# Which steps of cross-attention VectorE takes over from ScalarE, in the first two units

**Profiler page.** The page is one execution under the profiler, slowest core; times in us unless marked ns, Lnnn a source line. Parts: engine busy times, 40 slices in busy tenths (PEclk is TensorE's granted clock), DMA queues, the critical chain, the costliest instruction groups (busy, mean ns, idle before and its releaser), DMA issues.

```text
span 923.7 us, 15321 instructions
## 1 busy us (share of the span) xinstructions
PE 857.5 (93%) x5873; PEld 199.2 (22%) x5873; DVE 765.8 (83%) x1019; ACT 804.5 (87%) x893; POOL 89.6 (10%) x155
## 2 busy tenths in 40 slices
PE   6888889999999999999999999999999999999996
PEld 3622211111211111111112211111111111113442
DVE  6988776495699999999996499999999999864866
ACT  4687959999999999999998999999999999993322
POOL 4812021000000000000000000000000000000000
PEclk9978969999999999999999999999999999999999
DMA  7844152451132223331311022323233233313040
GB/s 259 120 110 110 29 124 86 193 163 46 45 97 61 89 76 103 97 85 64 104 61 41 26 102 60 105 75 108 75 90 83 82 93 90 121 36 97 0 126 23
DMA packets 25995, 82.16 MB, mean 89 GB/s; under 512 B 7689, under 2 KB 12153, under 8 KB 23821
## 3 DMA queue, kind: packets, MB, share of 16 engines
q0 software_dynamic: 10544, 45.21, 17.5%
q1 hardware_dynamic: 14366, 32.52, 12.7%
q10 hardware_dynamic: 1008, 3.41, 1.0%
HBM read 67.97 MB, written 11.38 MB: 86 GB/s over the span
## 4 chain that ended last, share of the span: by engine, by line
PE 52%; ACT 21%; DVE 16%; issue 8%; DMA 2%; POOL 1%; ACTq 0%; SPq 0%; DVEq 0%; POOLq 0%
PE ps L321 23%; ACT ring L349 20%; PE ps L292 17%; PE ps L1226 5%; DVE lane L365 3%; PE ps L1262 2%; DVE region_q L356 2%; DMA region_q<-sscr_self 1%; PE ps L684 1%; DVE bound_queries L365 1%; DVE ring L376 1%; DVE lane L363 1%; DVE region_q L360 1%; DVE region_q L359 1%; POOL region_q L558 1%
## 5 line engine op out<-in xcount | busy, mean ns | idle before, releaser
L349 ACT ACTIVATE ring<-ps 128x1024 f32<-128x1024 f32 (+1 forms) x823 | 758.8, 1049 | 31.3 <-PE ps L292 30.5
L321 PE MATMUL ps<-ring,vx_cross 128*9 128x512 f32 x2972 | 390.4, 597 | 0.0
L292 PE MATMUL ps<-region_q,region_k 52*128 52x512 bf16 x1600 | 281.9, 387 | 32.7 <-ACT ring L349 13.5
L292 PEld LDWEIGHTS ps<-region_q,region_k 52*128 52x128 bf16 x1600 | 67.1, 93 | 441.5 <-ACT ring L349 396.1
L365 DVE SCALAR_TENSOR_TENSOR lane<-lane,region_q 128x1024 f32<-128x1024 f32 x114 | 139.6, 1225 | 3.9
L356 DVE TENSOR_SCALAR region_q<-ps 128x1024 int32<-128x1024 f32 x57 | 69.6, 1221 | 36.3 <-PE ps L292 36.1
L365 DVE SCALAR_TENSOR_TENSOR bound_queries<-bound_queries,region_q 128x1024 f32<-128x1024 f32 x57 | 69.8, 1225 | 2.0
L321 PEld LDWEIGHTS ps<-ring,vx_cross 128*9 128x9 f32 x2972 | 44.4, 88 | 107.9 <-issue 85.5
L1346 ACT ACTIVATE ring<-ps 128x512 f32<-128x512 f32 (+1 forms) x28 | 16.7, 597 | 57.3 <-PE ps L1226 57.3
L321 PE MATMUL ps<-ring,vx_self 128*9 128x512 f32 (+3 forms) x384 | 44.3, 552 | 9.1 <-DVE ring L376 6.5
L1226 PE MATMUL ps<-xT,region_m 128*128 128x512 f32 (+1 forms) x112 | 52.6, 595 | 0.0
(11 more groups left out here) (219 smaller groups left out, 564.5 us busy)
## 6 DMA issues: line engine op xcount, KB each, us to landing
kst_self<-in_mask POOLq DMA_DIRECT2D x32, 400.5 KB, 4.3
yn<-in_mask POOLq DMA_DIRECT2D x24, 400.5 KB, 4.3
region_k<-kscr_cross SPq DMA_DIRECT2D x30, 300.0 KB
region_k<-kscr_cross SPq DMA_DIRECT2D x30, 200.0 KB
kscr_cross<-region_k POOLq DMA_DIRECT2D x24, 204.0 KB, 3.3
kTscr<-region_m POOLq DMA_DIRECT2D x1, 3264.0 KB, 10.2
region_m<-in_mask POOLq DMA_DIRECT2D x1, 3202.0 KB, 21.7
yn<-in_mask POOLq DMA_DIRECT2D x8, 398.5 KB, 3.6
```

Of the source, the lines that this page charges most:

```text
L292: last = pe.matmul(ps[:, 2 * (k % SLOTS) + a, at:at + m], key_stack(n, step.unit, step.pair, rows, kt), qs[rows, step.pair, q0:q0 + m], st ...
L321: ins = pe.matmul(ps[row:row + VW, pl.banks[step.unit], q0 - step.x * BANK:BANK], held, weights, start=kt == 0 if pl.causal else k == firs ...
L349: act.activation(out, banks, ACT.Exp).then_inc(sem(n + "_exped"), 1)
```

**Starting point.**

- median of 3 runs: 922.09 us (921.42 to 922.38)
- the profiled execution: 925.51 us, span 923.7 us
- PE busy: 857.5 us (93%)
- ACT busy: 804.5 us (87%)
- DVE busy: 765.8 us (83%)
- exponentials on ACT (line 349): 823, 758.8 us busy
- exponentials on DVE (line 356 begins one): 57
- chain that ended last: PE 52%, ACT 21%, DVE 16%, issue 8%

**Task.**

```
scores  = einsum('bhqd,bhkd->bhqk', q, k) / sqrt(8) + mask * -1e9   # 16 heads, 1024 x 6404
weights = softmax(scores)
ctx     = einsum('bhqk,bhkd->bhqd', weights, v)
```

**Modification.** Unit 0 lends four steps (8, 18, 30, 41) in place of two (10, 28). The four lent steps of unit 1 go from 2, 13, 24, 35 to 4, 14, 25, 36. In VectorE's program the first lent step of unit 0 is still followed by the bias sums and the mask counts, and then by all other lent steps of the unit. The order of the context tiles within a unit follows the positions; the sum over all tiles is the same. A batch of two lent steps is multiplied by the values 19 steps after its second.

```diff
-SHARED_AT = {0: (10, 28), 1: (2, 13, 24, 35), 2: (33, 44), 7: (4, 15, 28, 38), ...
+SHARED_AT = {0: (8, 18, 30, 41), 1: (4, 14, 25, 36), 2: (33, 44), 7: (4, 15, 28, 38), ...
...
             dve.tensor_reduce(goods[:, 1:2], mku[:, :], AX.X, ALU.add).then_inc(sem("goods_summed"), 1)
-            exponential_dve(dve, ch, CROSS, lent(0)[1])
+            for k in lent(0)[1:]:
+                exponential_dve(dve, ch, CROSS, k)
```

More of the change, by code:

```diff
@@ L59 @@
 EVENLY = (3, 16, 28, 41)
-SHARED_AT = {0: (10, 28), 1: (2, 13, 24, 35), 2: (33, 44), 7: (4, 15, 28, 38), 8: (9, 48), 9: (7, 20, 31, 42), 15: (6, 17, 28)}
+SHARED_AT = {0: (8, 18, 30, 41), 1: (4, 14, 25, 36), 2: (33, 44), 7: (4, 15, 28, 38), 8: (9, 48), 9: (7, 20, 31, 42), 15: (6, 17, 28)}
 FIRST_TILES = 25
```

**Predicted.** The prediction took ScalarE's exponentials to bound the kernel where the change acts. Its terms, +1.35 - 0.75 + 0.5, summed to +1.1 us (+0.12%), giving 923.1 us, between 920.8 and 925.2 us.

**Outcome.** Change in run time: +0.29%.

Timed in 22 runs each on shared chips, the changed kernel takes 923.46 us (median) and the kernel before 921.22 us. The ratio is 1.0029, 95% interval 1.0019 to 1.0039: the change makes the kernel slower by about 0.3%, which is some 2.7 us. (The ratios in this document are those recorded for runs of both kernels; they are not the quotient of two medians. The medians differ by 2.24 us.)

What follows compares the result with a forecast made beforehand.

Steps and rivals of the forecast that it cites:

- a late VectorE: Unit 0, new step 18: VectorE comes almost 4 us after its scores and empties its banks at 153.8, delaying step 21.
- the way to a faster kernel: Step 18: TensorE's slack and steps already scored absorb the late take, most of two saved steps arrives; 920.5 us, faster 0.12.
- The direct term: Unit 0, step 21: ScalarE begins it 1.35 us later than 152.85, although already spared step 18; +1.35 us.
- the 0.5 us for what follows: Behind the stall: TensorE late with its sums, and unit 1's last VectorE step, now 36, holding its eviction back; +0.5 us.
- its chance of slower: Whole kernel: slower by over 0.2%, if the stall lowers TensorE's clock as well; chance 0.27.
- The gain left over: Between step 21 and the second unit's end: one step left to gain, 0.6 to 0.9 us, entered as -0.75 us.
- two more VectorE steps: Steps given to VectorE each save ScalarE 0.92 us, less what TensorE cannot follow; two: 1.85 us at most, about 1.4 in practice.
- the other two moved positions have room, 11 to 13 steps each: Moved VectorE steps other than the late one: 11 to 13 steps of room each, no loss entered.

**Why the prediction had the right side and less than half the size.**

The kernel was forecast at 923.1 us, slower by 1.1 us for a late VectorE, and most likely within 0.2% of before. It took 923.46 us, inside the range of 920.8 to 925.2 us. That the two times lie 0.4 us apart is in part luck: the forecast started from 922.09 us, the median of three runs, and the kernel before has a median of 921.22 us over 22. The ratio of 1.0029 (1.0019 to 1.0039) is about 2.7 us, more than twice the loss forecast and beyond the 0.2%; a loss of that size had a chance of 0.27.

**The main cause, as forecast: VectorE comes late to the new step 18 of unit 0.** Between its steps 8 and 18 VectorE has 8.9 us of its own step and 2.4 us of bias and mask work to do, in the time in which the other engines go on ten steps. It took step 18 at 147.09 us, 3.4 us after the scores stood ready; the scores of step 21, which need the same two banks, waited 1.90 us, and ScalarE 1.86 us. With the bias work moved to unit 2 and every position kept, the kernel goes from 1.0029 to 0.9996 of the time of before. Its stretch "from mark to mark", from the exponential of the left-over context rows (line 677) in unit 0 to the one in unit 2, becomes 2.86 us shorter, 1.86 and 0.77 us of them as waits of ScalarE. With two VectorE steps as before, but at 8 and 18 in place of 10 and 28, so that nothing is saved, it is at 1.0041. The Trainium skill has the length of VectorE's instructions (VectorE: DVE Perf Modes, on the TRN2 errata): an fp32 tensor_tensor of N elements takes (N + 151) / 0.96 ns, which makes 1224 ns for 1024 as an estimate. The trace agrees, with 1224 ns for the tensor_tensor of that size in line 376; the six slow ones of VectorE's eight instructions per step, which are other operations of the same size, take 1.22 to 1.23 us.

The forecast named as the way to a faster kernel that steps already scored would absorb the late take. They did not: with three slots only steps 19 and 20 could be scored while step 18 stood in its banks, and ScalarE ran out of them.

**The direct term came out near.** The forecast said that ScalarE would begin step 21 1.35 us later than before, one spared step already counted. Measured from the left-over exponential, it began 148.86 - 136.12 = 12.74 us in place of 152.85 - 142.11 = 10.74 us, 2.00 us later; less 0.92 us for step 8, which is spared ahead of that mark, 1.08 us.

**The term that failed most was the 0.5 us for what follows.** It covered TensorE's return from the stall and the eviction of unit 1. For the first, ScalarE's wait of 0.77 us is there in the changed kernel and in none in which step 18 is taken in time. (Its wait of 0.26 us at the same place is also in the kernels with the bias work moved away, so it does not belong to the stall.) The second, measured by changing only unit 1, is 1.10 us (ratio 1.0013); with the bias work in unit 2, taking the last step back from 36 to 35 gave 0.84 us. Together that is 1.6 to 1.9 us, three to four times the estimate. The forecast had TensorE's clock only as a possibility behind its chance of slower, and the 0.77 us can be worked out from it. In the changed kernel the granted clock falls to 0.50, that is 1.2 of 2.4 GHz, just behind the stall (windows of time: stretch, length, busy us and count of PE, PEld, DVE, ACT and POOL, granted clock, DMA share, GB/s):

```profile
144.00:148.00 4.00, 2.32 (x20) 0.31 (x12) 3.76 (x9) 2.99 (x4) 0.00 (x0) 1.00 0.43 122
148.00:150.00 2.00, 1.63 (x10) 0.32 (x10) 1.90 (x4) 1.03 (x1) 0.00 (x0) 1.00 0.00 0
150.00:152.00 2.00, 2.00 (x12) 0.13 (x8) 1.97 (x2) 1.86 (x2) 0.00 (x0) 0.50 0.19 51
152.00:154.00 2.00, 2.00 (x16) 0.26 (x12) 1.93 (x3) 1.23 (x3) 0.00 (x0) 0.65 0.35 109
```

The eight value matmuls ahead of the scores that ScalarE waited 0.77 us for took 1.89 us there in place of 1.05 us, 0.84 us longer, which is more than the wait. No run has the stall without the fall of the clock, so this share is worked out and not measured by itself.

**The gain left over was put too high.** For one more step taken from ScalarE behind step 21 the prediction took 0.75 us off. The kernel with the bias work in unit 2 and unit 1's last step at 35 has that exponential less, and nothing late, and is 0.08 us longer from mark to mark than the kernel before: nothing of that step arrives. ScalarE's exponentials lie further apart instead: with the bias work in unit 2, the 39 from 148.21 us on took 36.39 us, 0.933 us each, where the kernel before has 52 in 48.07 us, 0.924 us each. The forecast took ScalarE as the bound there, but TensorE is busy for 33.96 of the 36 us from 154 to 190 us in the kernel before, and for 34.04 of the 36 us from 148 to 184 us with the bias work in unit 2. A TensorE with so little left over fits the missing gain; no run tested it.

With no gain behind step 21 the sum is 1.08 + 0.77 + 0.84 to 1.10 = 2.7 to 3.0 us, against 2.7 us by the ratio and 3.78 - 0.92 = 2.9 us by the traces. The estimate that two more VectorE steps bring at most 1.85 and in practice 1.4 us was also high: with nothing late, so that both saved steps stand free, the trace shows 0.92 us for step 8 less 0.08 us, and the ratio of 0.9994 (0.9979 to 1.0009) cannot be told from no gain.

The forecast also wrote that "the other two moved positions have room, 11 to 13 steps each". Three others moved, to 4, 14 and 25 of unit 1, and between 4 and 14 there are ten steps, with the eviction of unit 0 among them. In the changed kernel VectorE took step 14 of unit 1 at 187.53 us with no idle time before it, but no longer wait of ScalarE followed. With the bias work done just behind step 41 of unit 0 one did, of 0.52 us.

**What to carry to other kernels.**

An engine that is lent work has a schedule of its own: add up, in program order, what it does between two handed-over steps, and compare with the time in which the others reach the second. Here VectorE took step 8 at 135.80 us and TensorE had scored step 18 by 143.7 us, so 8.9 + 2.4 = 11.3 us of work stood against 7.9 us. The three slots gave little slack: TensorE was ready for the scores of step 21 at 148.37 - 1.90 = 146.47 us, so VectorE's first instruction of 1.22 us had to begin by about 145.3 us, 1.6 us after the scores of step 18. Look for a place where the lent engine waits anyway (9.5 us for the last values of unit 1 here) and put the side work there before adding steps; and when a last step of a batch moves by one, look for what was timed to come right behind it.

**What the runs showed of the hardware that was not expected.**

TensorE's granted clock fell behind one stall of 1.90 us in the changed kernel. The changed kernel's windows stand above; these are those of the kernel with the bias work in unit 2, in the same columns:

```profile
144.00:148.00 4.00, 3.85 (x30) 0.62 (x22) 3.90 (x5) 3.94 (x5) 0.04 (x1) 1.00 0.44 125
...
150.00:152.00 2.00, 2.00 (x20) 0.31 (x12) 1.97 (x2) 2.00 (x4) 0.00 (x0) 1.00 0.25 51
```

In the changed kernel it was busy 2.32 us of the four from 144 to 148 and ran at half clock around 151; in the other it was busy 3.85 us of the four and kept the whole clock. The same fall stands at the same place in the two other runs in which step 18 was taken late (0.50 from 150 to 152 us in both: unit 0 alone changed, and two steps at 8 and 18) and in none of the five kernels in which it was not, the kernel before among them. While it lasted, the eight value matmuls of the changed kernel took 1.89 us in place of 1.05 us. A wait of TensorE can so be paid for a second time. The Trainium skill (TensorE: Matmul & The Clock Gate, Part 1: The HAM clock gate) has the gate follow how busy the array has been of late, with 1.2 GHz as the level when it was not. The two traces above are in line with that, but the busy share of such a stretch does not settle it: the changed kernel was busy only 1.90 us of the four from 128 to 132 us and kept the whole clock until 150 us.

```profile
128.00:132.00 4.00, 1.90 (x16) 0.41 (x14) 3.29 (x4) 4.00 (x5) 2.25 (x5) 1.00 0.53 157
```

The granted clock also differs between executions of one program. The profiled execution of before had half clock from 128 to 140 us and took 925.51 us, where the median is 921.22 us. In the profiles with only unit 1 changed and with two steps at 8 and 18 it was 0.66 and 0.57 from 132 to 136 us, ahead of the first of the two marks as well; in the other five it was whole there. Most of the scatter of the times goes with it. Of 34 runs of the kernel before, the slowest (925.49 us) has the lowest mean granted clock, 0.979, and the fastest (919.07 us) has 0.990, the highest. That makes a comparison of two single spans worthless at this size, unless it is made from marks behind the stretch. What decides which execution has the fall was not looked into.

One thing stays open. From the start of the long row of exponentials in unit 2 to the end of ScalarE's share of cross-attention, the kernels with two VectorE steps in unit 0 take 570.83 to 570.89 us and those with four 571.09 to 571.17 us, though the positions of their VectorE steps from there on are the same. The 0.2 to 0.3 us were not looked into.
